# Two-layer ternary feed-forward on 8 cores: the second group's layer 2 by Strassen's seven products

**Profile.** How to read it: one execution, slowest core, us unless ns; L and a number is a source line. 1 busy time by engine, 2 the same in 40 slices (tenths; PEclk the granted TensorE clock), 3 DMA queues, 4 the chain that set the end, 5 groups by cost and what they waited for, 6 DMA issues and landing times.

```text
span 147.8 us, 1900 instructions; the slowest of 8 cores (146.3 to 147.8 us)
## 1 busy us (share of the span) xinstructions
PE 130.4 (88%) x691; PEld 65.6 (44%) x691; DVE 104.7 (71%) x209; ACT 85.5 (58%) x143; POOL 43.4 (29%) x35
## 2 busy tenths in 40 slices
PE   1004997899999999999999799999999999999993
PEld 1002795444444442444443454444444444444682
DVE  0669897997999948988889967777777748410110
ACT  4007776389999699979962738767777700000000
POOL 4039999999930000000000000000000000799000
PEclk9999999999999999999999999999999999999999
DMA  5999999999999920000000000000000000005702
GB/s 166 256 293 316 325 325 346 335 325 353 313 332 346 328 82 0 0 0 0 0 4 0 0 0 0 2 4 0 0 0 0 0 0 4 0 0 205 268 24 71
DMA packets 4954, 18.56 MB, mean 126 GB/s; under 512 B 561, under 2 KB 817, under 8 KB 4050
## 3 DMA queue, kind: packets, MB, share of 16 engines
q1 hardware_dynamic: 4946, 18.45, 38.1%
HBM read 16.35 MB, written 2.10 MB: 125 GB/s over the span
## 4 chain that ended last, share of the span: by engine, by line
PE 47%; ACT 17%; DVE 15%; POOL 9%; DMA 6%; issue 3%; SPq 1%; ACTq 0%; DVEq 0%
PE ph L754 22%; PE po L780 14%; POOL w_q L298 9%; DMA w_raw<-w 6%; ACT w_q L344 3%; ACT h L375 3%; ACT above L343 3%; PE po L858 3%; ACT h_parts L371 3%; ACT w_q L332 3%; DVE w_q L519 2%; DVE h_parts L531 2%; DVE bn L436 2%; DVE w_q L525 2%; DVE conv_sum L626 2%
## 5 line engine op out<-in xcount | busy, mean ns | idle before, releaser
L754 PE MATMUL ph<-xt_hi,w_q 128*128 128x512 f16 x128 | 48.5, 379 | 0.5 <-DVE w_q L519 0.5
L754 PE MATMUL ph<-xt_lo,w_q 128*128 128x512 f16 x128 | 48.5, 379 | 0.0
L298 POOL TENSOR_SCALAR w_q<-w_raw 128x512 f16<-128x512 f32 x16 | 32.0, 2032 | 7.6 <-DMA w_raw<-w 7.6
L371 ACT ACTIVATE h_parts<-ph,b_s 128x512 f16<-128x512 f32 x32 | 22.7, 708 | 12.9 <-PE ph L754 12.9
L304 POOL TENSOR_TENSOR x_rest<-x_rest,b_all 128x512 f32<-128x512 f32 x4 | 4.9, 1270 | 84.7 <-DVE b_all L692 84.7
L531 DVE TENSOR_TENSOR h_parts<-h,h_parts 128x512 f16<-128x512 f32 x32 | 22.1, 694 | 10.6 <-ACT h L375 10.6
L375 ACT ACTIVATE h<-ph,b_s 128x512 f32<-128x512 f32 x32 | 22.6, 706 | 0.0
L780 PE MATMUL po<-w_q,h_parts 128*128 128x512 f16 x96 | 21.1, 379 | 0.0
L754 PEld LDWEIGHTS ph<-xt_hi,w_q 128*128 128x128 f16 x128 | 12.5, 98 | 15.9 <-issue 1.2
L754 PEld LDWEIGHTS ph<-xt_lo,w_q 128*128 128x128 f16 x128 | 12.5, 98 | 14.8
L726 PE MATMUL ps<-ident 128*128 128x256 f16 x49 | 8.8, 340 | 10.7 <-DVE consts_chain L478 10.7
(11 more groups left out here) (81 smaller groups left out, 129.8 us busy)
## 6 DMA issues: line engine op xcount, KB each, us to landing
w_raw<-w SPq DMA_DIRECT2D x9, 512.0 KB, 12.7
w_raw<-conv_w SPq DMA_DIRECT2D x4, 1024.0 KB, 19.0
w_raw<-w SPq DMA_DIRECT2D x3, 1024.0 KB, 20.3
xs<-memory_rows SPq DMA_DIRECT2D x2, 512.0 KB, 20.6
x_rest<-x_rows SPq DMA_DIRECT2D x2, 512.0 KB, 22.6
out_rows<-consts_chain SPq DMA_DIRECT2D x4, 256.0 KB, 2.1
consts_chain<-chain_rest_rows SPq DMA_DIRECT2D x1, 768.0 KB, 7.4
out_rows<-x_rest SPq DMA_DIRECT2D x3, 256.0 KB, 2.5
```

The lines of the kernel that those rows point to most:

```text
L298: nc.gpsimd.tensor_scalar(w1_q[:, c, :], w1_raw[:, c, :], 0.0, SIGN_SIZE, ALU.is_ge, ALU.subtract).then_inc(w1_signs_made, 1)
L371: nc.scalar.activation(h_hi[:, c, :], z_bank(g, c)[:, :], ACT.Relu, bias=b1_s[:, c:c + 1], scale=size)
L754: last = nc.tensor.matmul(z_bank(g, c)[:, :], w1_q[:, c, k * P:(k + 1) * P], part[:, k, :], start=(k == 0 and part is xt_hi), stop=(k == C ...
```

**Starting point.**

| what | us |
|---|---|
| median of 3 runs | 151.89 |
| span of the profiled execution, slowest core (core 2) | 147.8 |
| spans of all cores | 146.3 to 147.8 |
| busy TensorE, VectorE, ScalarE, GpSimd | 130.4, 104.7, 85.5, 43.4 |
| granted TensorE clock | 1.000 of full |
| last matmuls end, last VectorE instruction ends | 145.3, 145.7 |
| TensorE busy in 89.3 to 117.0 (layer 1 of the second group) | 27.70 |
| GpSimd busy in 54.0 to 117.0 | 0.00 |

**Reference program.**

```python
x = x + xattn(ctx, layernorm(x), conv_w, conv_b)   # a shifted copy, and a small convolution for few rows
def ffn(x, W1, b1, W2, b2):
    Wq1, Wq2 = quantize(W1), quantize(W2)          # each weight becomes -1, 0 or 1
    h = relu(einsum('bsd,fd->bsf', x, Wq1) + b1)   # d = 512, f = 2048
    return einsum('bsf,df->bsd', h, Wq2) + b2
x = x + ffn(layernorm(x), W1, b1, W2, b2)          # x: (4, 2048, 512) float32
```

**Patch.** The second group's layer 2 takes the hidden units in pairs of chunks, the rows in halves of 256 (low and high) and the output columns in halves of 256 (left and right). It forms seven products in the place of eight, in the order m1, m2, m6, m5, m7, m3, m4, each of 32 matmuls of 256 columns. For four of them the left operand is a sum or difference of h quarters (`sums`: the first by VectorE, three by GpSimd; ScalarE rounds all four to fp16, VectorE writes the fp16 rest); for four the right operand is a sum or difference of w2 quarters (`combine_w2`, VectorE). The products are combined into the output rows by VectorE. The b2 correction is made by GpSimd in two instructions a chunk, its spread stands behind chunk 12 of layer 1, and its copies behind pair 6. SCALE goes from 32 to 16.

```diff
+PAIRS = CF // 2
+GH = G // 2
+COMBS = 4
+CS = COMBS * GH
...
-SCALE = 32.0
+SCALE = 16.0
...
+B2_SPREAD_AFTER = 6
+B2_SPREAD_AT = 12
...
+STORES = ((LOW, LEFT), (HIGH, RIGHT), (LOW, RIGHT), (slice(2, 3), LEFT), (slice(3, 4), LEFT))
...
+        sums = sb("sums", [P, SUM_RING, CS], F32)
...
+        over = w2_raw[:, 0:2, :]
+        h_comb = w1_raw[:, :, :].rearrange("p c d -> p (c d)").bitcast(F16).rearrange(
+            "p (n s x) -> p n s x", n=PAIRS, s=2)
+        w2_comb = w2_raw[:, 0:CF // 2, :].rearrange("p c d -> p (c d)").bitcast(F16).rearrange(
+            "p (j n d) -> p j n d", j=4, n=PAIRS)
+        w2_pair = w2_q[:, :, :].rearrange("p (n two) d -> p n (two d)", two=2)
+
+        def h32_pair(p):
+
+            ring = p % (2 * H32_RING // 2)
+            place = (h32[:, :, :], xs[:, 0, :, :])[ring // (H32_RING // 2)]
+            first = 2 * (ring % (H32_RING // 2))
+            return place[:, first:first + 2, :].rearrange("p c g -> p (c g)")
...
+        m1, m2, m6, m5, m7, m3 = po[0], po[1], ps[0], ph[0], ph[1], ph[2]
+        m4_tiles = (ph[3], po[0])
+        m1_copy, u2, u3 = conv_rows, conv_sum, conv_bias
...
+            def scale_over(c):
+
+                pool.wait_ge(w2_quant, c + 1)
+                if c >= 2:
+                    pool.wait_ge(over_added, c - 1)
+                nc.gpsimd.tensor_scalar(over[:, c % 2, :], w2_q[:, c, :], b1_over[:, c:c + 1], None,
+                                        ALU.mult).then_inc(over_scaled, 1)
+
+            def add_over(c):
+
+                pool.wait_ge(over_scaled, c + 1)
+                if c > 0:
+                    pool.wait_ge(over_added, c)
+                nc.gpsimd.tensor_tensor(b2_sum[:, :], b2_sum[:, :], over[:, c % 2, :], ALU.add).then_inc(over_added, 1)
+
+            pool.wait_ge(b1_capped, 1)
+            scale_over(0)
+            pool.wait_ge(b2_loaded, DMA)
+            for c in range(1, CF):
+                scale_over(c)
+                add_over(c - 1)
+            add_over(CF - 1)
+
             def add_b2(g, t, made, count):
 
                 pool.wait_ge(made, count)
                 nc.gpsimd.tensor_tensor(x1(g, t), x1(g, t), b2_all[:, :], ALU.add).then_inc(x1_biased, 1)
 
+            def add_sums(p):
+
+                pair, made = h32_pair(p), sums[:, p % SUM_RING, :]
+                pool.wait_ge(h32_ready, CF + 2 * p + 2)
+                if p >= SUM_RING:
+
+                    pool.wait_ge(comb_ready, p + 1 - SUM_RING)
+                nc.gpsimd.tensor_tensor(made[:, 2 * GH:3 * GH], pair[:, 0:GH], pair[:, GH:2 * GH], ALU.subtract)
+                pool.wait_ge(first_summed, p + 1)
+                nc.gpsimd.tensor_tensor(made[:, GH:2 * GH], made[:, 0:GH], pair[:, 0:GH], ALU.subtract).then_inc(
+                    pool_summed, 1)
+                pool.wait_ge(pool_summed, 2 * p + 1)
+                nc.gpsimd.tensor_tensor(made[:, 3 * GH:4 * GH], pair[:, 2 * GH:3 * GH], made[:, GH:2 * GH],
+                                        ALU.subtract).then_inc(pool_summed, 1)
+
+            for p in range(PAIRS - 2):
+                add_sums(p)
...
             pool.wait_ge(b2_ready, QUARTERS * QUARTERS)
             for t in range(T):
                 add_b2(1, t, x1_moved, T + t + 1)
+            for p in range(PAIRS - 2, PAIRS):
+                add_sums(p)
...
+            def hidden(c):
+                p, odd = divmod(c, 2)
+                act.wait_ge(z_ready, CF + c + 1)
+                if c == 0:
+                    act.wait_ge(y_ready, T)
+                    act.wait_ge(h_ready, CF)
+                size = 1.0 / SIGN_SIZE
+                raw = slice(0, G if odd else GH)
+                nc.scalar.activation(h_hi[:, c, raw], z_bank(1, c)[:, raw], ACT.Relu, bias=b1_s[:, c:c + 1], scale=size)
+                if not odd and p >= H32_RING:
+
+                    act.wait_ge(first_summed, p + 1 - H32_RING)
+                    act.wait_ge(pool_summed, 2 * (p + 1 - H32_RING))
+                nc.scalar.activation(h32_pair(p)[:, odd * G:(odd + 1) * G], z_bank(1, c)[:, :], ACT.Relu,
+                                     bias=b1_s[:, c:c + 1], scale=size).then_inc(h32_ready, 1)
+
+            def comb_hi(p):
+
+                act.wait_ge(pool_summed, 2 * p + 2)
+                nc.scalar.activation(h_comb[:, p, 0, :], sums[:, p % SUM_RING, :], ACT.Copy).then_inc(comb_hi_ready, 1)
...
+            for p in range(PAIRS):
+                hidden(2 * p)
+                hidden(2 * p + 1)
+                if p > 0:
+                    comb_hi(p - 1)
+            comb_hi(PAIRS - 1)
+            act.wait_ge(product_ready, 1)
+            nc.scalar.activation(m1_copy[:, :], m1[:, :], ACT.Copy, scale=1.0 / SCALE).then_inc(m1_copied, 1)
...
+            def hidden_rest(c):
+                p, odd = divmod(c, 2)
+                raw = slice(0, G if odd else GH)
+                dve.wait_ge(h32_ready, CF + c + 1)
+                nc.vector.tensor_tensor(h_lo[:, c, raw], h32_pair(p)[:, odd * G:(odd + 1) * G][:, raw], h_hi[:, c, raw],
+                                        ALU.subtract).then_inc(h_ready, 1)
+
+            def first_sum(p):
+
+                pair = h32_pair(p)
+                if p >= SUM_RING:
+                    dve.wait_ge(comb_ready, p + 1 - SUM_RING)
+                nc.vector.tensor_tensor(sums[:, p % SUM_RING, 0:GH], pair[:, GH:2 * GH], pair[:, 3 * GH:4 * GH],
+                                        ALU.add).then_inc(first_summed, 1)
+
+            def comb_rest(p):
+                dve.wait_ge(comb_hi_ready, p + 1)
+                nc.vector.tensor_tensor(h_comb[:, p, 1, :], sums[:, p % SUM_RING, :], h_comb[:, p, 0, :],
+                                        ALU.subtract).then_inc(comb_ready, 1)
+
+            def combine_w2():
+
+                left_of = (w2_pair[:, :, LEFT], w2_pair[:, :, D + LEFT.start:D + LEFT.stop])
+                right_of = (w2_pair[:, :, RIGHT], w2_pair[:, :, D + RIGHT.start:D + RIGHT.stop])
+                t1, t2, t3, t4 = (w2_comb[:, j] for j in range(4))
+                dve.wait_ge(w2_sides_made, CF)
+                nc.vector.tensor_tensor(t3, right_of[1], right_of[0], ALU.subtract).then_inc(w2_comb_ready, 1)
+                dve.wait_ge(w2_comb_ready, 1)
+                nc.vector.tensor_tensor(t2, t3, left_of[0], ALU.add).then_inc(w2_comb_ready, 1)
+                nc.vector.tensor_tensor(t1, right_of[0], left_of[0], ALU.subtract).then_inc(w2_comb_ready, 1)
+                dve.wait_ge(w2_comb_ready, 2)
+                nc.vector.tensor_tensor(t4, left_of[1], t2, ALU.subtract).then_inc(w2_comb_ready, 1)
...
+            def add_product(bank, tiles_of, cols, half=slice(0, 2)):
+
+                rows = x1_rest[:, tiles_of, cols]
+                return nc.vector.scalar_tensor_tensor(rows, bank[:, :].rearrange("p (t d) -> p t d", t=2)[:, half, :],
+                                                      1.0 / SCALE, rows, ALU.mult, ALU.add)
+
+            def add_sum(total, tiles_of, cols):
+                rows = x1_rest[:, tiles_of, cols]
+                return nc.vector.tensor_tensor(rows, total[:, :].rearrange("p (t d) -> p t d", t=2), rows, ALU.add)
+
+            def sum_up(total, bank, so_far):
+                return nc.vector.scalar_tensor_tensor(total[:, :], bank[:, :], 1.0 / SCALE, so_far[:, :], ALU.mult,
+                                                      ALU.add)
...
+            def spread_b2():
+                dve.wait_ge(b2_spread, 1)
+                for q in range(QUARTERS):
+                    for to in range(QUARTERS):
+                        nc.vector.tensor_copy(b2_all[to * QP:(to + 1) * QP, q * DQ:(q + 1) * DQ],
+                                              ps[1][q * QP:(q + 1) * QP, 0:DQ]).then_inc(b2_ready, 1)
+
+            for p in range(PAIRS):
+                hidden_rest(2 * p)
+                hidden_rest(2 * p + 1)
+                first_sum(p)
+                if p > 0:
+                    comb_rest(p - 1)
+                if p == B2_SPREAD_AFTER:
+                    spread_b2()
+            comb_rest(PAIRS - 1)
+            combine_w2()
+
+            dve.wait_ge(x1_biased, T)
+            dve.wait_ge(m1_copied, 1)
+            low_left = link(add_sum(m1_copy, LOW, LEFT))
+            dve.wait_ge(product_ready, 2)
+            after(low_left)
+            add_product(m2, LOW, LEFT).then_inc(part_ready, 1)
+
+            dve.wait_ge(product_ready, 3)
+            u2_made = link(sum_up(u2, m6, m1_copy))
+            after(u2_made)
+            low_right = link(add_sum(u2, LOW, RIGHT))
+
+            dve.wait_ge(product_ready, 4)
+            high_right = link(add_product(m5, HIGH, RIGHT))
+            after(low_right)
+            low_right = link(add_product(m5, LOW, RIGHT))
+
+            dve.wait_ge(product_ready, 5)
+            u3_made = link(sum_up(u3, m7, u2))
+            after(u3_made)
+            add_sum(u3, HIGH, RIGHT).then_inc(part_ready, 1)
+            high_left = link(add_sum(u3, HIGH, LEFT))
+
```

(157 more changed lines are left out.)

9 lines of the change are left out of this document (removed).

**Forecast.** TensorE was taken to bound the kernel. m6 at 135 to 137, five products (17.2) and a tail of 2.3 end at 155 to 157; with 3 us added for the correction, a span near 157; predicted 160.5 us, range 154.5 to 167.

**Effect.** Run time went up by 21.7%.

The changed kernel takes 183.18 us (median of 4 runs, 182.49 to 184.57) against 152.22 us for the kernel before: a ratio of 1.217 (95% interval 1.208 to 1.226). It is 31 us slower. The profiled execution went from 147.8 to 180.7 us.

What follows compares the result with a forecast made beforehand.

Steps and rivals of the forecast that it cites:

- The correction ends late: GpSimd's b2 correction, from 58 us, ends at about 101 (at most 111), delaying pair 0's sums; about 3 us added.
- The sums keep step with layer 1: Second layer 1: VectorE finishes pair 5's sums and reaches the b2 copies near 117 us, about when layer 1 ends.
- The chain in front of m6: Layer 2: b2 copies, tile additions, late sums, rounding and w2 sums bring m6 to 135 to 137; TensorE idles 8 to 10.
- Seven products are 3.4 us cheaper: Layer 2: seven products of 32 matmuls at about 0.108 take 24.2 us in place of about 27.6.

**Why the prediction was wrong.**

The forecast was slower, 160.5 us with a range of 154.5 to 167; it became 183.18 us, a ratio of 1.217. The direction was right, the size was not, and the range missed by 16 us.

**The main cause of the outcome, and the step that failed.** The forecast took every VectorE time from rows in which GpSimd was idle, and added GpSimd's work as if the two engines ran side by side. They do not: a VectorE instruction that reads two operands from SBUF waits for a running GpSimd addition, and GpSimd waits for VectorE in turn. With the b2 correction alone moved to GpSimd, and nothing of Strassen's algorithm in the kernel, the time was 162.56 us, ratio 1.075; the 16 quantising instructions of w2 went from 0.68 to 1.04 us, and the stage ahead of the second layer 1 from 32.2 to 41.5 us, just as in the full change. The forecast had put nothing at all for that stage: it looked for the correction's cost only where somebody waits for its result. Of the 31 us, 13.6 went when the correction was left out of the changed kernel (169.59 us), 9.7 more when the operands of the products were put ahead of the b2 work in the queues (159.88), and 6.0 more when VectorE made all the sums itself (153.90). The first and the last of these are what GpSimd's help cost, nearly two thirds of the loss.

The Trainium skill (SBUF — State Buffer, Who interferes with whom) says it in a sentence: "A DVE instruction with two SBUF inputs contends with a GpSimd instruction that reads SBUF". In the section "SBUF: two separate sides" it adds that whichever of the two starts first gets the shared pair of ports for the whole instruction. The trace agrees for GpSimd's two-operand additions: an operation of 4 columns took up to 1.16 us in place of 0.16 and ended 0.02 us after the addition beside it, and instructions with one SBUF input and one in PSUM kept 0.69. For GpSimd's scaling, which also reads SBUF, the measurement differs, and it decides: a two-operand instruction of 512 columns that lay beside a scaling took its old 0.68 us, others up to 1.17, and the scaling up to 2.33 where its shortest was 1.56.

**The correction ends late: right in kind, mis-sized.** It was put at 101 us, with a bound of 111; it ended at 111.9. The scaling had been put at 1.3 us; it took 1.56 at its shortest and 1.83 on average. ScalarE stood 5.8 us for the first sums. I had added 3 us for all this, and it was worth 13.6: by stages 9.3 us ahead of the second layer 1, 3.0 in it and 1.2 behind it. Of the 9.3 us some 1.7 are TensorE's clock after it had stood for 4.6 us. My sum was also not carried through: 155 to 157 and 3 more is 158 to 160, and not the span near 157 from which I took 160.5; carried through it gives some 163, still far below 183.

**The sums keep step with layer 1: wrong.** I had let the b2 copies start as layer 1 ends, which takes TensorE's 3.45 us for a pair of chunks as the pace of the sums. It was 4.0, since GpSimd's three sums and VectorE's work make each other wait. With all four sums on VectorE a pair took 3.54 us, and the time fell from 159.9 to 153.9 us. So the copies began at 135.7 and not at 117 us: they stand behind the sums of six pairs, which GpSimd made from 111.9, the end of the correction, to 133.5. The first of the two waits in layer 2, for the last parts of h behind the copies, was therefore 8.0 us where I had put about 2.

**The chain in front of m6: right, and some of its terms too short.** I had named it link by link: b2 copies, additions to four tiles, late sums of pairs 6 and 7, rounding, w2 sums. With the late sums and the w2 sums put ahead of the b2 work the kernel without the correction went from 169.6 to 159.9 us, so the order was worth 9.7 us. From the start of the copies to m6 I had 19 us; it was 22.9. The additions took 5.8 and not 5, the late sums 5.2 and not 4.2, and the two w2 sums 4.5 us, beside GpSimd, where alone they took 2.5. The copies took 5.05 us where I had 4, but nothing had lengthened them: I had read them short, as their group is 4.6 us busy and, with the gaps between them, 5.06 us long in the kernel before:

```profile
121.47 5.06 DVE L692 COPY b_all<-ps 32x128 f32<-32x128 f32 x16 [1.61 <-PE ps L849]
```

The rounding and the rest of the sums, 1.06 and 1.23 us, were as I had put them, and so was the wait in front of m6, 9.8 us where I had 8 to 10.

**Seven products are 3.4 us cheaper: right.** With the products alone, without any sums, layer 2 took 25.1 in place of 28.3 us and the kernel 149.27 us, ratio 0.985.

**Left out: the clock after a wait.** I had taken 3.45 us for m6, as for every product; it took 5.45 for its 32 matmuls. Granted clock of the changed kernel in five stretches of layer 2; the columns are TensorE, its weight loads, VectorE, ScalarE and GpSimd busy, the granted clock, and DMA:

```profile
131.00:141.20 10.20, 1.86 (x15) 1.19 (x13) 9.46 (x23) 4.78 (x8) 2.73 (x3) 0.70 0.00 0
141.20:148.60 7.40, 7.33 (x50) 5.79 (x50) 3.08 (x3) 0.00 (x0) 7.32 (x7) 0.73 0.01 2
148.60:158.60 10.00, 0.22 (x3) 0.00 (x0) 6.94 (x5) 2.60 (x3) 9.92 (x8) 0.67 0.16 61
158.60:164.00 5.40, 5.37 (x33) 4.14 (x34) 4.61 (x4) 0.00 (x0) 1.10 (x1) 0.66 0.21 81
164.00:178.00 14.00, 14.00 (x129) 12.34 (x127) 5.77 (x9) 0.00 (x0) 0.00 (x0) 1.00 0.19 66
```

After each of the two waits of 8 and 10 us TensorE worked for some time at half its clock (the 1.2 GHz of its two levels; the slices at 5 tenths in the page's line) and then at full. The 50 matmuls after the first wait took 7.56 us and not 5.4, m6 5.45 and not 3.5: about 4 us in all.

What stays open is whether VectorE's copies of b2, the tail and the w2 sums can be placed so that the 2.2 us of the products remain. It was not tried. The best of these kernels with the full set of products and sums, without the correction, was still at a ratio of 1.018 to the kernel before, its output rows waiting for b2 in a tail of 6.3 in place of 2.5 us.

**What to carry to other kernels.**

Before work is given to an idle GpSimd, list what VectorE does at that time: each of its instructions with two operands in SBUF may have to wait for a GpSimd instruction. Here a sum cost 0.42 us on VectorE and 0.72 on an undisturbed GpSimd, and the kernel was 6.0 us slower with three of four sums on GpSimd than with all four on the busier VectorE. Charge moved work in the stage where it runs, not only where its result is waited for. And when a helper chore (here b2's copies and additions) stands in a queue ahead of the operands of the bounding engine, exchange the two first: it was worth 9.7 us of 169.6.

**What the runs showed of the hardware.**

- VectorE beside a GpSimd addition, both reading SBUF: VectorE's fp16 instruction with two tensor operands of 512 columns took 0.68 us alone and up to 1.76 when it started inside an addition of 1.40; it ended 0.54 us after that addition. An instruction of 4 columns took 0.16 alone and 0.96 on average beside GpSimd.
- VectorE beside a GpSimd scaling of one operand, which reads SBUF too: eight of those fp16 instructions started inside one and took 0.65 to 0.83 us.
- Both sides wait: GpSimd's scaling took 1.56 us at its shortest and up to 2.33; its sums of 256 columns 0.72 and up to 1.64.
- VectorE's one-operand TENSOR_SCALAR of 512 columns, 0.54 us alone, took 0.81. The Trainium skill (SBUF — State Buffer, Who interferes with whom) counts tensor_scalar among those that can take the shared pair; this row agrees.
- VectorE's sum of 2048 columns with fp16 operands took 1.22 us, and so did its difference of 1024 columns with an fp32 operand: twice the columns in the same time. The Trainium skill (VectorE: DVE Perf Modes, Rules for kernel authors) gives tensor_tensor a factor of 2 for bf16 from SBUF to SBUF; these rows have fp16 and show the same factor.
- A matmul of 256 columns comes every 0.109 us with a new weight load each (98 ns), so weight loads did not hold back seven products of half-size tiles.
